# Rows without neighbours: the mean by a matmul instead of a masked copy, in a four-layer graph kernel

## The chip, the cores and the metric

The kernel runs on one core of a Trainium2 chip. Its time is the device time of one execution in microseconds (us). Lower is better. The profile is of one execution; its engines are TensorE (PE; its weight loads, PEld, are shown apart), VectorE (DVE), ScalarE (ACT), GpSimd (POOL) and SyncE (SP).

## The reference: what is computed

Eight graphs of 1024 nodes with 64 features share one adjacency matrix. Four layers follow each other, each as x = x + layer(relu(layernorm(x)), adj): an attention layer with ELU, a mean over neighbours with a linear part, a softmax per feature over neighbours, and an attention layer with ReLU. A node without neighbours is what the change is about. In the three softmax layers its logits are all the same masked value, so its softmax is flat and it gets the plain mean over all nodes:

```
masked = jnp.where(adj[None, :, :] > 0, e, NEG_INF)
attention = jax.nn.softmax(masked, axis=-1)
h_prime = jnp.matmul(attention, h)
return jax.nn.elu(h_prime)
...
logits = jnp.where(mask[None, :, :, None], logits, jnp.float32(-1000000000.0))
attn = jax.nn.softmax(logits, axis=2)
out = jnp.einsum('bijd,bjd->bid', attn, feat)
```

In the mean layer such a node gets zero from its neighbours.

## The kernel before

An item is one layer of one graph; there are 32, eight for each of the layers ATT0, MEAN, CHAN and ATT3. Each engine has its own program, written out by hand, and semaphores tie them. The function run calls step(a, b, m, f, half) once for each item and once more. In one step item a gets its layer norm and projection, item b its operands, item m its large matmuls and item f its finish. So four items are in work at a time, and half picks one of two buffers.

What happens in a step of an attention layer, by engine:

- TensorE. main_M works the 1024 output rows in eight tiles i of 128. Each tile takes 48 matmuls in ATT0 and ATT3: for each of eight source blocks j, three with the weights C (tile hits, edges of one sign of the logit) and three with miss (also tile hits, the others). The three moving operands top, rest and low are one f32 value cut into three bf16 parts, each 65 columns wide, the 65th giving the denominator. Tile 0 waits for C in four pairs of blocks (c_done). Between tiles stand the small jobs: mxt_B (L998) after tile 1, mbc_B (L1014, L1015) after tile 2, tr_A (L967) after tile 4, proj_A (L983) after tile 6 and s1_A (L990) after tile 7.
- ScalarE. below_B writes eight sign masks (L829) for item b, evac_M scales and copies four PSUM banks of item m (L852), hT_A and hp_A (L776) take item a's transpose and projection out of PSUM. Its queue is in order, and in it hp_A of item a stands right ahead of the last two masks of item b.
- VectorE. miss_B (L440) and cmp_B (L448) turn the masks, a pair of blocks at a time, into miss and C. top_B, rest_B and low_B make the three parts. diff_half (L506) adds the two halves of the sums into num.

The mean over all nodes is made by mbc_B or mxt_B as a PSUM block that stands on all 128 partitions. hm_B (L433) scales it into hm. The vector lone is 1.0 for a node without neighbours. The function fill writes the mean over the rows of num in which lone is set (L520), and rden_F adds lone to the denominator (L529), so that a row without neighbours is divided by 1:

```
v.copy_predicated(num[:, par, :, 0:D], spread(lone[:].bitcast(I32), D), along(hm[:, par]))\
    .then_inc(S["filled_done"], 1)
...
v.tensor_tensor(den[:], num[:, par, :, D], lone[:], ALU.add).then_inc(S["den_done"], 1)
```

MEAN has no fill. CHAN takes 24 matmuls a tile, 128 columns wide, with the weights maskT; its denominators get lone in the copy out of PSUM (L858), which stays. Ahead of the loop, the setup transposes the adjacency matrix, counts neighbours with 64 matmuls of one column (L1130), spreads the parameter rows over the partitions (L1134) and turns the counts into lone (L742, L744).

Of the kernel before, what the change touches and what calls it, by code (L numbers as in the profile page):

```python
# [5 lines left out]
ALU = mybir.AluOpType  # L6
# [3 lines left out]
I32 = mybir.dt.int32  # L10
# [30 lines left out]
def build(nc, x_in, adj_in, w_in, out):  # L41
# [4 lines left out]
    VQ = 2 * V  # L46
    CH = T // 2
    PAIR = 2
    PAIRS = T // PAIR
    NR = 6  # L50

    with ExitStack() as ctx:
        def sb(name, shape, dt=F32):
            return ctx.enter_context(nc.sbuf_tensor(name, shape, dt))
# [61 lines left out]
        hsum = sb("hsum", [P, 2])  # L116
        hm = sb("hm", [P, 2, D])
        z08 = sb("z08", [P, T])
# [16 lines left out]
        num = sb("num", [P, 2, T, VQ])  # L135
        den = sb("den", [P, T])
        rden = sb("rden", [P, T, D])
# [18 lines left out]
        DEG = 2 * VQ  # L156

        def mask_bank(t):
            return acc[:, t % CH].bitcast(BF16).rearrange("p (j i) -> p j i", i=P)

# [3 lines left out]
            ab_done e1_done ln1_done feat_done sc_done smb_done shift_done  # L164
            smx_done mxt_done mcol_done diag_done mbc_done hm_done z08_done pre_done ex_done
            vq_done below_done c_done miss_done scm_done ee_done chE_done topcopy_done top_done rest_done low_done main_done
            diff_done den_done rden_done att_done filled_done en_done em1_done
            conv_done conv_relu_done osum_done ocent_done osq_done oss_done ovar_done orstd_done
# [9 lines left out]
        def avg_item(l, b):  # L178
            return B * (0, 0, 1, 2)[l] + b + 1
# [55 lines left out]
        def _(sync):  # L235
# [11 lines left out]
            for half in range(2):  # L247
# [18 lines left out]
        def _(pool):  # L266
# [14 lines left out]
            pool.wait_ge(S["ident_g"], 1)  # L281
            g.tensor_copy(identb[:], ident[:]).then_inc(S["identb_g"], 1)

            def rstd_A(a):
# [50 lines left out]
        def _(dve):  # L335
# [181 lines left out]

            def fill(f, par):

                v.copy_predicated(num[:, par, :, 0:D], spread(lone[:].bitcast(I32), D), along(hm[:, par]))\  # L520
                    .then_inc(S["filled_done"], 1)

            def rden_F(f, par):
                if not f:
                    return
                if f[0] in ATT:
                    n = att_item(*f)
                    dve.wait_ge(S["diff_done"], 2 * n)
                    v.tensor_tensor(den[:], num[:, par, :, D], lone[:], ALU.add).then_inc(S["den_done"], 1)  # L529
                    fill(f, par)  # L530
                    dve.wait_ge(S["den_done"], n)
                    v.reciprocal(rden[:, :, 0], den[:]).then_inc(S["rden_done"], 1)
                if f[0] == CHAN:
                    v.reciprocal(rden[:], num[:, par, :, D:2 * D]).then_inc(S["rden_done"], 1)  # L534
                if f[0] == MEAN:
                    dve.wait_ge(S["conv_relu_done"], f[1] + 1)
                    v.tensor_reduce(osum[:], sr[:], AX_X, ALU.add).then_inc(S["osum_done"], 1)

            def att_F(f, par):
                if not f:  # L540
                    return
                if f[0] != MEAN:
                    r = spread(rden[:, :, 0], D) if f[0] in ATT else rden[:]
                    dve.wait_ge(S["rden_done"], avg_item(*f))
                    dve.wait_ge(S["filled_done"], avg_item(*f))
                    if f[0] != ATT0:
# [43 lines left out]
            def step(a, b, m, f, half):  # L590
# [3 lines left out]
                if b and b[0] in ATT:  # L594
# [4 lines left out]
                    if not from_chan:  # L599
                        rden_F(f, other)  # L600
                    else:
                        fill(f, other)
                    var_A(a)
# [22 lines left out]
                elif b and from_chan:  # L626
                    sum_A(a)
                    cent_A(a)
                    diff_F(f, other)
                    fill(f, other)  # L630
                    var_A(a)
# [10 lines left out]
                else:  # L642
# [5 lines left out]
                    rden_F(f, other)  # L648
                    if f and f[0] == CHAN:
                        fill(f, other)  # L650
                    diag_B(b)
# [80 lines left out]
            for k in range(PAIRS):  # L732
                miss_B((0, 0), 0, k)
            for k in range(PAIRS):
                cmp_B((0, 0), 0, k)
# [4 lines left out]
            v.tensor_copy(b0[:], par_rows[:, NR * D + 1:NR * D + 2])  # L740
            dve.wait_ge(S["deg_ps"], 1)
            v.tensor_copy(deg[:], acc[:, CH - 1, DEG:DEG + T]).then_inc(S["deg_sb"], 1)  # L742
            dve.wait_ge(S["deg_sb"], 1)
            v.tensor_scalar(lone[:], deg[:], 0.0, None, ALU.is_equal)  # L744
            v.tensor_scalar(some[:], deg[:], 0.0, None, ALU.is_gt)
# [11 lines left out]
        def _(act):  # L757
# [192 lines left out]
            maskT_part(7)  # L950
            s1_A((0, 1))
            run(act, step)


        @block.tensor
        def _(pe):
# [47 lines left out]
            def mbc_B(b, par):  # L1004
# [12 lines left out]
                last.then_inc(S["mbc_done"], 1)  # L1017

            def main_M(m, par, i):

# [14 lines left out]
                if i == T - 2 and very_first(m):  # L1035
                    pe.wait_ge(S["deg_sb"], 1)
                cuts = (upper(top[:, par]), upper(rest[:, par]), low[:, par])
                rowt = slice(i * P, (i + 1) * P)
                if l in ATT:

                    for j in range(T):
                        if i == 0 and j % PAIR == 0:
                            pe.wait_ge(S["c_done"], PAIRS * (att_item(*m) - 1) + j // PAIR + 1)
                        for s_ in range(3):
                            mm(acc[:, c, o:o + V], C[:, par, j, rowt], cuts[s_][:, j, 0:V],  # L1045
                               start=(j == 0 and s_ == 0), stop=False)
                        for s_ in range(3):
                            last = mm(acc[:, c, o + V:o + VQ], miss[:, par, j, rowt], cuts[s_][:, j, V:VQ],  # L1048
                                      start=False, stop=(j == T - 1 and s_ == 2))
                else:  # L1050
                    for j in range(T):
                        for s_ in range(3):
                            last = mm(acc[:, c, o:o + w], maskT[:, j, rowt], cuts[s_][:, j, 0:w],  # L1053
                                      start=(j == 0 and s_ == 0), stop=(j == T - 1 and s_ == 2))
# [104 lines left out]
```

## Time and profile before

| what | value |
| --- | --- |
| time, median of 3 runs | 524.29 us |
| lowest, highest | 523.53, 529.41 us |
| the profiled execution | 529.05 us |
| its span, first to last instruction | 527.2 us |
| mean granted TensorE clock | 0.946 of full speed |
| TensorE busy | 456.0 us, 9940 matmuls |
| TensorE weight loads busy | 427.4 us |
| VectorE busy | 442.2 us, 837 instructions |
| ScalarE busy | 340.8 us, 739 instructions |
| GpSimd busy | 112.8 us, 95 instructions |

The span is 1.85 us shorter than the execution's own time. Busy times are sums over the span; since matmuls are pipelined, a busy TensorE isn't one at its peak. By the trace the setup takes the first 46 us or so, ATT0 runs to about 158 us, MEAN to 240 us, CHAN to 383 us, and ATT3 to the end.

### The profile page before, as it was taken

The numbers are of one execution on the slowest core, as the hardware profiler recorded it, in microseconds if no ns is written. First come the engines' busy times: TensorE is split into PE (matmuls) and PEld (weight loads), VectorE is DVE, ScalarE is ACT, GpSimd is POOL, SyncE is SP. The second block draws the span as 40 slices with busy tenths as digits, with TensorE's granted clock in tenths as the row PEclk, the third lists the DMA queues.
The fourth block names the chain that finished last, engine by engine and source line by source line (L and its number), as shares of the span: only waits on it lengthen the run. The fifth ranks groups of instructions, "written<-read, shape, count | busy, mean of one in ns | idle before, by whom it ended". The sixth has DMA issues, their size and how long they took to land.

```text
span 527.2 us, 21839 instructions
## 1 busy us (share of the span) xinstructions
PE 456.0 (86%) x9940; PEld 427.4 (81%) x9940; DVE 442.2 (84%) x837; ACT 340.8 (65%) x739; POOL 112.8 (21%) x95
## 2 busy tenths in 40 slices
PE   1669999999989987785886998989989799999995
PEld 1458889988889886784786998989979689988895
DVE  3698999999986687887679888889699989999882
ACT  1564889888883654465555566753777578787851
POOL 2201112122122255543321111111101202222000
PEclk9967999999998998999699798999999899999999
DMA  7600010011122222341101111101101111110112
GB/s 247 249 11 2 4 22 11 16 22 24 23 44 43 44 42 43 54 71 22 21 2 21 21 23 21 22 2 22 22 1 24 23 42 42 44 25 22 43 44 62
DMA packets 10364, 20.37 MB, mean 39 GB/s; under 512 B 2720, under 2 KB 2720, under 8 KB 9760
## 3 DMA queue, kind: packets, MB, share of 16 engines
q0 software_dynamic: 5616, 10.23, 11.3%
q1 hardware_dynamic: 3600, 4.52, 2.5%
q10 hardware_dynamic: 1056, 4.23, 2.1%
q8 instruction: 78, 1.28, 1.0%
q14 instruction: 14, 0.11, 0.1%
HBM read 6.65 MB, written 2.10 MB: 17 GB/s over the span
## 4 chain that ended last, share of the span: by engine, by line
DVE 35%; PE 33%; ACT 17%; issue 6%; POOL 1%; ACTq 0%; DVEq 0%; POOLq 0%
PE acc L1045 9%; PE acc L1048 8%; PE acc L1053 7%; ACT below L829 6%; PE pj L983 5%; DVE hits L440 4%; DVE hits L448 4%; DVE rden L534 4%; DVE rest L485 3%; DVE low L493 3%; ACT h L795 2%; PE tp L967 1%; DVE var L362 1%; DVE cent L355 1%; DVE lnsum L347 1%
## 5 line engine op out<-in xcount | busy, mean ns | idle before, releaser
L1045 PE MATMUL acc<-top,hits 128*128 128x65 bf16 x1024 | 193.4, 195 | 14.5 <-DVE hits L448 14.5
L1045 PE MATMUL acc<-rest,hits 128*128 128x65 bf16 x1024 | 193.2, 196 | 0.0
L1048 PE MATMUL acc<-low,hits 128*128 128x65 bf16 x1024 | 193.2, 194 | 0.0
L1048 PE MATMUL acc<-rest,hits 128*128 128x65 bf16 x1024 | 193.1, 195 | 0.0
L1048 PE MATMUL acc<-top,hits 128*128 128x65 bf16 x1024 | 193.0, 194 | 0.0
L1045 PE MATMUL acc<-low,hits 128*128 128x65 bf16 x1024 | 192.9, 194 | 0.0
L1053 PE MATMUL acc<-top,maskT 128*128 128x64 bf16 (+1 forms) x1024 | 145.7, 212 | 5.3 <-DVE low L493 5.3
L1053 PE MATMUL acc<-rest,maskT 128*128 128x64 bf16 (+1 forms) x1024 | 145.4, 212 | 0.0
L1053 PE MATMUL acc<-low,maskT 128*128 128x64 bf16 (+1 forms) x1024 | 145.2, 210 | 0.0
L829 ACT ACTIVATE below<-s1bc,hp 128x1024 int8<-128x1024 f32 x128 | 142.3, 1140 | 0.3 <-DVE smx L395 0.2
L1045 PEld LDWEIGHTS acc<-top,hits 128*128 128x128 fp8e4 x1024 | 101.3, 99 | 26.7 <-DVE hits L448 16.3
L288 POOL TENSOR_TENSOR rstd<-vare,mhalf 128x8 f32<-128x8 f32 x32 | 60.8, 1901 | 249.7 <-DVE vare L364 249.7
L1053 PEld LDWEIGHTS acc<-top,maskT 128*128 128x128 fp8e4 x1024 | 99.7, 100 | 8.1 <-DVE low L493 5.7
L1045 PEld LDWEIGHTS acc<-rest,hits 128*128 128x128 fp8e4 x1024 | 100.4, 98 | 0.8
L1048 PEld LDWEIGHTS acc<-low,hits 128*128 128x128 fp8e4 x1024 | 100.7, 98 | 0.0
L1045 PEld LDWEIGHTS acc<-low,hits 128*128 128x128 fp8e4 x1024 | 100.5, 98 | 0.0
L1053 PEld LDWEIGHTS acc<-rest,maskT 128*128 128x128 fp8e4 x1024 | 99.5, 100 | 0.8 <-issue 0.2
L1048 PEld LDWEIGHTS acc<-rest,hits 128*128 128x128 fp8e4 x1024 | 100.1, 98 | 0.0
L1048 PEld LDWEIGHTS acc<-top,hits 128*128 128x128 fp8e4 x1024 | 99.8, 97 | 0.0
L1053 PEld LDWEIGHTS acc<-low,maskT 128*128 128x128 fp8e4 x1024 | 99.1, 99 | 0.0
L321 POOL DMA_DIRECT2D x<-dx x31 | 27.9, 900 | 138.1 <-DVE dx L551 53.4
L763 ACT ACTIVATE sq<-cent 128x512 f32<-128x512 f32 x32 | 20.2, 630 | 51.5 <-DVE cent L355 51.4
(142 smaller groups left out, 937.4 us busy)
## 6 DMA issues: line engine op xcount, KB each, us to landing
x<-dx POOLq DMA_DIRECT2D x31, 256.0 KB, 3.3
hits<-in_adj ACTq DMA_DIRECT2D x4, 1024.0 KB, 8.7
x<-betas POOLq DMA_DIRECT2D x8, 256.0 KB, 3.3
out_x<-x SPq DMA_DIRECT2D x8, 256.0 KB, 2.6
x<-in_x SPq DMA_DIRECT2D x1, 1536.0 KB, 14.8
x<-in_x SPq DMA_DIRECT2D x2, 256.0 KB, 2.9
betas<-in_L_gnn_ln_beta SPq DMA_DIRECT2D x1, 256.0 KB, 25.4
acol<-in_L_gnn_a ACTq DMA_DIRECT2D x4, 0.2 KB, 2.5
```

Source lines behind the costliest of these rows:

```text
L288: g.tensor_tensor(rstd[:], vare[:], mhalf[:], ALU.pow).then_inc(S["ln_rstd"], 1)
L321: g.dma_start(out=x[:, b], in_=dx[:, par], accum_op=ALU.add).then_inc(S["x_done"], 16)
L440: v.tensor_tensor(words(miss[:, par, js]), words(below[:, js]), words(maskT[:, js]), ALU.bitwise_and)\
L448: v.tensor_tensor(words(C[:, par, js]), words(miss[:, par, js]), words(maskT[:, js]), ALU.bitwise_xor)\
L485: v.tensor_tensor(rest[:, par, :, 0:w], top[:, par, :, 0:w], upper(top[:, par])[:, :, 0:w], ALU.subtract).then_inc(S["rest_done"], 1)
L534: v.reciprocal(rden[:], num[:, par, :, D:2 * D]).then_inc(S["rden_done"], 1)
L763: s.activation(sq[:], cent[:], ACT.Square, scale=float(D) ** -0.5).then_inc(S["ln_sq"], 1)
L829: s.activation(below[:, j], s1bc[:], ACT.Sign, bias=hp[:, par, j, 1:2]).then_inc(S["below_done"], 1)
L983: last = mm(pj[:, t // 2, o:o + g], hT[:, t], w[:, 0:g], start=True, stop=True)
L1045: mm(acc[:, c, o:o + V], C[:, par, j, rowt], cuts[s_][:, j, 0:V], start=(j == 0 and s_ == 0), stop=False)
L1048: last = mm(acc[:, c, o + V:o + VQ], miss[:, par, j, rowt], cuts[s_][:, j, V:VQ], start=False, stop=(j == T - 1 and s_ == 2))
L1053: last = mm(acc[:, c, o:o + w], maskT[:, j, rowt], cuts[s_][:, j, 0:w], start=(j == 0 and s_ == 0), stop=(j == T - 1 and s_ == 2))
```

## The change

Rows without neighbours no longer get the mean by a copy. One more matmul in each row tile adds it to the sums in PSUM, between the last C matmuls and the last miss matmuls of a tile (ahead of the last block's in CHAN). Its weights are lone3, in which the row of tile i that says which nodes are without neighbours stands on partitions 0, 64 and 96, and zeros between. Its moving operand is mean3, which holds the mean's upper bf16 part on partition 0, the next part on partition 64 and the last one on partition 96, 65 columns wide with 1.0 in the 65th on partition 0, so that the denominator also gets its 1. It contracts over 97 partitions.

```
-                if f and f[0] != MEAN:
-                    dve.wait_ge(S["filled_done"], avg_item(*f))
-                v.tensor_scalar(hm[:, par], pj[:, 1, MEANS:MEANS + D], 1.0 / N, None, ALU.mult).then_inc(S["hm_done"], 1)
+                n = avg_item(*b)
+                if n < 3:
+                    dve.wait_ge(S["zero_done"], 2)
+                v.tensor_scalar(mean3[:, par, 0:D], pj[:, 1, MEANS:MEANS + D], 1.0 / N, None, ALU.mult).then_inc(S["hm_done"], 1)
+                for q, before, after in ((PARTS[1], "hm_done", "mid_done"), (PARTS[2], "mid_done", "mean3_done")):
+                    dve.wait_ge(S[before], n)
+                    part = mean3[q:P, par:par + 1, 0:D]
+                    v.tensor_tensor(part, part, upper(part), ALU.subtract).then_inc(S[after], 1)
...
-            def fill(f, par):
-
-                v.copy_predicated(num[:, par, :, 0:D], spread(lone[:].bitcast(I32), D), along(hm[:, par]))\
-                    .then_inc(S["filled_done"], 1)
...
-                    v.tensor_tensor(den[:], num[:, par, :, D], lone[:], ALU.add).then_inc(S["den_done"], 1)
-                    fill(f, par)
-                    dve.wait_ge(S["den_done"], n)
-                    v.reciprocal(rden[:, :, 0], den[:]).then_inc(S["rden_done"], 1)
+                    dve.wait_ge(S["diff_done"], 2 * att_item(*f))
+                    v.reciprocal(rden[:, :, 0], num[:, par, :, D]).then_inc(S["rden_done"], 1)
...
+            def lone_M(m, par, i):
+
+                c, o = i // 2, i % 2 * VQ
+                w = V if m[0] in ATT else D
+                if i == 0:
+                    pe.wait_ge(S["mean3_done"], avg_item(*m))
+                if i == 0 and very_first(m):
+                    pe.wait_ge(S["lone3_in"], 16 * 3)
+                k = PARTS[2] + 1
+                mm(acc[:, c, o:o + w], lone3[0:k, i], upper(mean3[0:k, par:par + 1, 0:w])[:, 0], start=False, stop=False)
```

The other calls of fill go too. The setup gets a new path for lone3: VectorE makes lone ahead of its four cmp_B, TensorE transposes it, ScalarE copies it to SBUF in bf16, SyncE stores it in device memory, waits for that, and reads it back three times.

```
+            sync.wait_ge(S["lonet_done"], 1)
+            sync.dma_start(lone_rows, lonet[:]).then_inc(S["lonedram_done"], 16)
+            sync.wait_ge(S["lonedram_done"], 16)
+            sync.wait_ge(S["zero_done"], 1)
+            for q in PARTS:
+                sync.dma_start(lone3[q:q + 1].rearrange("o t p -> o (t p)"), lone_rows.rearrange("(o t) p -> o (t p)", o=1))\
+                    .then_inc(S["lone3_in"], 16)
...
+            act.wait_ge(S["lonet_ps"], 1)
+            s.activation(lonet[:], lonet_bank, ACT.Copy).then_inc(S["lonet_done"], 1)
...
+            pe.wait_ge(S["lone_done"], 1)
+            nc.tensor.transpose(lonet_bank, lone[:], ident[:]).then_inc(S["lonet_ps"], 1)
             pe.wait_ge(S["row_in"], ROW_IN)
             mm(acc[:, CH - 2, 0:NR * D + 2], ones[0:1, :], rows[:], start=True, stop=True).then_inc(S["rows_ps"], 1)
             run(pe, step)
```

VectorE in the third step of ATT0, from the end of one item's sums to the means of the next, before:

```order
93 L506 TENSOR_TENSOR num<-acc,num 128x4x65
94 L529 TENSOR_TENSOR den<-num,lone 128x8
95 L520 COPY_PREDICATED num<-lone,hm 128x8x64
96 L532 RECIPROCAL rden<-den 128x8
...
106 L421 TENSOR_SCALAR pre<-z 128x8
107 L433 TENSOR_SCALAR hm<-pj 128x64
108 L370 SCALAR_TENSOR_TENSOR h<-cent,rstd 128x512
109 L465 SCALAR_TENSOR_TENSOR vq<-ex 128x8
```

The same place in the changed kernel:

```order
97 L527 TENSOR_TENSOR num<-acc,num 128x4x65
98 L544 RECIPROCAL rden<-num 128x8
...
108 L437 TENSOR_SCALAR pre<-z 128x8
109 L450 TENSOR_SCALAR mean<-pj 128x64
110 L454 TENSOR_TENSOR mean<-mean 64x64
111 L454 TENSOR_TENSOR mean<-mean 32x64
112 L386 SCALAR_TENSOR_TENSOR h<-cent,rstd 128x512
113 L486 SCALAR_TENSOR_TENSOR vq<-ex 128x8
```

Two instructions are gone behind the sums, and two small ones stand behind the scaled mean, ahead of h and vq.

TensorE at the end of the first row tile in the changed kernel (before, the rows are the same without L1036):

```order
65 L1064 MATMUL acc<-top,hits 128x65
66 L1064 MATMUL acc<-rest,hits 128x65
67 L1064 MATMUL acc<-low,hits 128x65
68 L1036 MATMUL acc<-mean,lone 128x65
69 L1069 MATMUL acc<-top,hits 128x65
```

One matmul is added in each row tile of ATT0, CHAN and ATT3.

SyncE behind the loads of the setup in the changed kernel, with its waits:

```order
16 L257 DMA betas<-in_L_gnn_ln_beta 128x8x64
17 L260 DMA lone_rows<-lonet 8x128 [waits lonet_done]
18 L264 DMA lone<-lone_rows 1x1024 [waits zero_done,lonedram_done]
19 L264 DMA lone<-lone_rows 1x1024 x2
20 L272 DMA out_x<-x 128x512 [waits x_done] x7
```

Four transfers stand ahead of those of the output.

## Rows read from the trace of the kernel before

**Rows 1.** Busy time by stretch: start:end, length, engines, then TensorE's clock, DMA share, GB/s

```profile
41.00:46.20 5.20, 5.20 (x96) 5.18 (x96) 5.03 (x16) 0.00 (x0) 0.00 (x0) 0.50 0.01 3
...
94.50:110.50 16.00, 15.54 (x412) 14.50 (x409) 15.51 (x34) 14.12 (x25) 3.14 (x2) 1.00 0.11 20
...
462.00:478.00 16.00, 15.54 (x407) 14.50 (x409) 14.89 (x33) 13.07 (x24) 3.08 (x2) 1.00 0.15 36
```

**Rows 2.** Chain that ended last, in ATT3: start us, us, what

```profile
459.48 1.00 PE pj L983 x8
...
463.94 0.70 DVE hits L448
...
475.40 1.00 PE pj L983 x8
```

**Rows 3.** The same chain, in ATT0

```profile
93.61 0.66 DVE cent L355
...
99.72 0.12 ACT ex L818
...
109.61 0.66 DVE cent L355
```

**Rows 4.** Instructions of ScalarE, then VectorE, in ATT0, in order of time

```profile
105.32 2.17 ACT L829 ACTIVATE below<-s1bc,hp 128x1024 int8<-128x1024 f32 x2
...
107.53 0.69 DVE L440 TENSOR_TENSOR hits<-below,maskT 128x512 int32<-128x512 int32 x1
```

**Rows 5.** Chain that ended last, in CHAN

```profile
290.85 9.38 PE acc L1053 x120
```

**Rows 6.** Groups by line: engine, operation, count, busy us, mean ns, idle before

```profile
L1045 PE MATMUL acc<-top,hits 128*128 128x65 bf16 x1024 | 193.4, 195 | 14.5 <-DVE hits L448 14.5
...
L1045 PEld LDWEIGHTS acc<-low,hits 128*128 128x128 fp8e4 x1024 | 100.5, 98 | 0.0
...
L520 DVE COPY_PREDICATED num<-lone,hm 128x512 f32<-128x512 int32 x24 | 18.1, 753 | 3.9 <-ACT num L858 3.9
...
L1106 PEld LDWEIGHTS acc<-identb,mask 128*128 128x128 bf16 x64 | 5.2, 153 | 4.6 <-DVE mask L701 4.5
...
L529 DVE TENSOR_TENSOR den<-num,lone 128x8 f32<-128x8 f32 x16 | 2.7, 166 | 0.5
```

**Rows 7.** VectorE in order of time, the last item's finish

```profile
522.53 0.74 DVE L520 COPY_PREDICATED num<-lone,hm 128x512 f32<-128x512 int32 x1
523.16 0.19 DVE L532 RECIPROCAL rden<-den 128x8 f32<-128x8 f32 x1
```

**Rows 8.** VectorE in order of time, turn from CHAN to ATT3

```profile
402.01 0.21 DVE L433 TENSOR_SCALAR hm<-pj 128x64 f32<-128x64 f32 x1
402.15 0.68 DVE L370 SCALAR_TENSOR_TENSOR h<-cent,rstd 128x512 f32<-128x512 f32 x1
```

**Rows 9.** ScalarE, then VectorE, in a CHAN step, in order of time

```profile
316.37 0.63 ACT L763 ACTIVATE sq<-cent 128x512 f32<-128x512 f32 x1 [1.90 <-DVE cent L355]
...
317.04 0.69 DVE L362 TENSOR_REDUCE var<-sq 128x8 f32<-128x512 f32 x1
```

**Rows 10.** TensorE in order of time: transposes in the setup, then a tile in ATT0

```profile
20.10 1.02 PE L1106 MATMUL acc<-identb,mask 128*128 128x128 bf16 x14
...
91.22 0.20 PE L1045 MATMUL acc<-rest,hits 128*128 128x65 bf16 x1
...
92.27 0.19 PE L1048 MATMUL acc<-low,hits 128*128 128x65 bf16 x1
```

**Rows 11.** Setup, in order of time: TensorE's two, then VectorE's

```profile
39.45 1.65 PE L1134 MATMUL acc<-rows,ones 1*128 1x386 f32 x2
41.02 0.23 PE L1045 MATMUL acc<-top,hits 128*128 128x65 bf16 x1
...
40.03 2.49 DVE L448 TENSOR_TENSOR hits<-hits,maskT 128x512 int32<-128x512 int32 x4
```

**Rows 12.** DMA issues: count, KB each, us to landing

```profile
acol<-in_L_gnn_a ACTq DMA_DIRECT2D x4, 0.2 KB, 2.5
```

More of the change, by code:

```diff
@@ L47, in build @@
     CH = T // 2
+    PARTS = (0, 64, 96)
     PAIR = 2
@@ L116, in build @@
         hsum = sb("hsum", [P, 2])
-        hm = sb("hm", [P, 2, D])
+        mean3 = sb("mean3", [P, 2, V])
+        lonet = sb("lonet", [T, P], BF16)
+        lone3 = sb("lone3", [P, T, P], BF16)
+        lone_rows = nc.dram_tensor("lone_rows", [T, P], BF16).ap()
         z08 = sb("z08", [P, T])
@@ L135, in build @@
         num = sb("num", [P, 2, T, VQ])
-        den = sb("den", [P, T])
         rden = sb("rden", [P, T, D])
@@ L156, in build @@
         DEG = 2 * VQ
+        lonet_bank = acc[0:T, CH - 1, DEG + T:DEG + T + P]
         def mask_bank(t):
@@ L164, in build @@
             ab_done e1_done ln1_done feat_done sc_done smb_done shift_done
-            smx_done mxt_done mcol_done diag_done mbc_done hm_done z08_done pre_done ex_done
+            smx_done mxt_done mcol_done diag_done mbc_done hm_done mid_done mean3_done zero_done lone_done lonet_ps lonet_done lonedram_done lone3_in z08_done pre_done ex_done
             vq_done below_done c_done miss_done scm_done ee_done chE_done topcopy_done top_done rest_done low_done main_done
-            diff_done den_done rden_done att_done filled_done en_done em1_done
+            diff_done rden_done att_done en_done em1_done
             conv_done conv_relu_done osum_done ocent_done osq_done oss_done ovar_done orstd_done
@@ L282, in _ @@
             g.tensor_copy(identb[:], ident[:]).then_inc(S["identb_g"], 1)
+            g.memset(mean3[:], 0.0)
+            g.memset(lone3[:], 0.0).then_inc(S["zero_done"], 1)
+            pool.wait_ge(S["zero_done"], 1)
+            g.memset(mean3[0:1, :, D:V], 1.0).then_inc(S["zero_done"], 1)
             def rstd_A(a):
@@ L544, in att_F @@
                     dve.wait_ge(S["rden_done"], avg_item(*f))
-                    dve.wait_ge(S["filled_done"], avg_item(*f))
                     if f[0] != ATT0:
@@ L600, in step @@
                         rden_F(f, other)
-                    else:
-                        fill(f, other)
                     var_A(a)
@@ L629, in step @@
                     diff_F(f, other)
-                    fill(f, other)
                     var_A(a)
@@ L648, in step @@
                     rden_F(f, other)
-                    if f and f[0] == CHAN:
-                        fill(f, other)
                     diag_B(b)
@@ L733, in _ @@
                 miss_B((0, 0), 0, k)
+            dve.wait_ge(S["deg_ps"], 1)
+            v.tensor_copy(deg[:], acc[:, CH - 1, DEG:DEG + T]).then_inc(S["deg_sb"], 1)
+            dve.wait_ge(S["deg_sb"], 1)
+            v.tensor_scalar(lone[:], deg[:], 0.0, None, ALU.is_equal).then_inc(S["lone_done"], 1)
             for k in range(PAIRS):
@@ L740, in _ @@
             v.tensor_copy(b0[:], par_rows[:, NR * D + 1:NR * D + 2])
[L741 to L744, printed above, removed]
             v.tensor_scalar(some[:], deg[:], 0.0, None, ALU.is_gt)
@@ L1035, in main_M @@
                 if i == T - 2 and very_first(m):
-                    pe.wait_ge(S["deg_sb"], 1)
+                    pe.wait_ge(S["lonet_done"], 1)
                 cuts = (upper(top[:, par]), upper(rest[:, par]), low[:, par])
@@ L1046, in main_M @@
                                start=(j == 0 and s_ == 0), stop=False)
+                        if j == T - 1:
+                            lone_M(m, par, i)
                         for s_ in range(3):
@@ L1051, in main_M @@
                     for j in range(T):
+                        if l == CHAN and j == T - 1:
+                            lone_M(m, par, i)
                         for s_ in range(3):
```

2 lines of the change are left out of this document (removed).

## The prediction

> **What bounds the kernel now.** I read three views: busy time by stretch, to find where the time goes, then the chain of waits, for what ends last in a step, and then the instructions in order, for what stands right behind or beside that chain.
>
> By stretch, a step of an attention layer takes 16.0 us, and both TensorE (15.54) and VectorE (15.51 in ATT0, 14.89 in ATT3) look full [rows 1]. Shares don't tell which one sets the step. The chain does. In ATT3 it goes round once in 16 us: the projection (L983) of item a on TensorE, then ScalarE, which takes it out of PSUM and only then makes the last two masks of item b, then VectorE's last miss and C (L440, L448), then TensorE's matmuls from tile 0's seventh block up to the next projection. The projections start at 459.48 and 475.40, which is 15.92 us apart [rows 2]. Of that, TensorE's stretch is the part from 464.6, when the last C is there, to 476.4, the end of the projection: 11.8 us. I call this ring the TensorE ring. Anything that TensorE issues inside it moves the step.
>
> In ATT0 the chain of waits runs elsewhere: from the layer norm's cent on VectorE to ScalarE, on ScalarE up to ex, back to VectorE, and there up to the next cent, 93.61 to 109.61, again 16.00 us [rows 3]. I call it the VectorE ring. But the other ring is right beside it: the last two masks end at 105.32 + 2.17 = 107.49, and the miss that needs them starts at 107.53 [rows 4]. So in ATT0 both rings are as good as equal, with at most some 0.05 us between them. What is added to either is added to the step, and what is taken from one alone gives nothing.
>
> CHAN's inner steps go round through VectorE, GpSimd and ScalarE, with TensorE partly beside; the entry into CHAN and its last steps pass through TensorE's tiles [rows 5]. MEAN is hardly touched.
>
> **Part 1, VectorE in a step.** Removed in the attention layers: den (166 ns) and fill (753 ns) [rows 6]. Such instructions overlap a little: in the last item's finish the fill starts at 522.53 and the reciprocal behind it at 523.16, so the fill takes 0.63 of the queue, and den some 0.08 more, together 0.71 us [rows 7]. Added are two subtractions of 64 columns, each waiting for the one before. The nearest row is hm itself, 64 columns in 0.21 us, with the next instruction 0.14 behind it when there is no wait [rows 8]. With a wait the whole 0.21 and some 0.03 count, so from hm to h it is 0.24 + 0.24 + 0.14 = 0.62 in place of 0.14: 0.48 more. Net, VectorE has 0.23 us less to do in a step.
>
> Where does that lie? Both edits stand between cent and vq. There the VectorE ring runs on ScalarE to ex at 99.72 [rows 3], and VectorE works beside it. The 0.23 us come off the part that hides. What is late next is ex, unchanged. So the removal is worth nothing in a step of ATT0, and nothing in ATT3, where the ring is TensorE's. In a CHAN step the fill stands between cent and var, but var waits for ScalarE's sq, which runs 316.37 to 317.00, and starts at 317.04 [rows 9]: with the fill gone VectorE waits there instead. I book nothing for it, and for the subtractions nothing either, since VectorE sits idle behind them until ScalarE's part of top is there.
>
> Two places are different. After the last item nothing hides the finish, so its 0.71 us is a gain: -0.7 [rows 7]. At the turn from CHAN to ATT3 the chain stays on VectorE through hm, h and vq [rows 8], for two items, while the fill there is hidden by ScalarE: 2 x 0.48 = +1.0 (bounds 0 and 1.0). In the step before the last one VectorE waits for TensorE while the fill would run, and ex covers half of the subtractions: +0.25.
>
> **Part 2, the added matmuls.** How much one costs isn't in the trace, so I bound it. If it goes at the pace of its neighbours, it is (92.27 - 91.22) / 34 = 31 ns, from 35 starts in a row [rows 10]. Its weights are bf16, and those of its neighbours fp8. The bf16 transposes of the setup are the only matmuls with bf16 weights: fourteen in 1.02 us, of which the last takes 226 ns or so, thus (1.02 - 0.23) / 13 = 61 ns each [rows 10]. That is with 128 columns streamed and not 65, so 61 is an upper end if the load hides at all behind a neighbour. If it doesn't hide, add to 31 the difference of the two weight loads, 153 - 98 = 55 ns: 86 ns [rows 6]. The load of bf16 is visibly longer, and the neighbour it could hide behind lasts only 31. I take the middle of the first two, 46 ns, and keep 31 and 86 for the range.
>
> The Trainium skill (TensorE: Matmul & The Clock Gate, section on weight-path perf modes) says that a fast weight load reads four fp8 or two bf16 elements at a time. By that, 128 bf16 columns are 64 cycles, as an estimate from that page, which 65 streamed columns would hide, and the cost would be the 31 ns; the sum would be 2 us lower. The same page's section on LDWEIGHTS puts a plain load of 128 columns at 107 ns, by which the sum would be some 7 us higher; the 61 ns pace of the transposes speaks against it here [rows 10].
>
> How many count? In the TensorE ring those of tiles 0 to 6, since the projection stands behind tile 6: seven a step. ATT0 has seven such rings and then its last item, whose eight tiles are all on the chain since MEAN follows on TensorE: 7 x 7 + 8 = 57. ATT3 has six rings (items 0 to 5), two matmuls in the step of item 6, which VectorE ends, and eight in the last item, which runs alone: 42 + 2 + 8 = 52. Together 109 x 46 ns = **+5.0 us**. The cover that could swallow them is TensorE's idle time before the last C, about 1 us a step [rows 6], but that idle time is the ring itself coming round and not slack.
>
> In CHAN about 20 lie on the chain (two stretches of 120 matmuls, as the one at 290.85 [rows 5], and the last item with its surroundings): 20 x 46 ns = 0.9, less 0.1 where a fill stood behind the last sums. **+0.8**.
>
> **Part 3, the setup.** This is the step that I am least sure of. The first tile now needs lone3 before its last block. VectorE gets to lone behind its four L440, which end at 40.03 [rows 11], plus 0.48 for the first item's subtractions, since VectorE is without a gap there; deg and lone take 0.35: 40.9. Transposing takes TensorE some 0.3, ScalarE's copy 0.3: 41.5. A small transfer lands 2.5 us after its issue [rows 12], so the store is in at 44.0. Only then are the three reads issued, about 0.35 apart, and the third lands at 44.0 + 0.7 + 2.5 = 47.2. TensorE now starts the first tile at 41.02 + 0.48 + 1.4, because the spreading of the rows (1.65 us, from 39.45 [rows 11]) is queued behind the transpose that waits for lone: 42.9. At 5.22 / 95 = 55 ns each (the clock was 0.50, the lower level of 1.2 GHz [rows 1]) the 45 matmuls ahead of the new one end at 45.4. Before, they ended at 43.5. So TensorE stands idle from 45.4 to 47.2 and is 3.7 us late. Queued behind it are all of the first item's sums, and with them the first projection, on which the first ring starts; the trace has TensorE busy without a gap from there to it, so nothing absorbs it. An idle TensorE may also see its full clock later: at 31 in place of 55 ns that is 24 ns for each matmul, and I add 0.5 for twenty of them. **+4.2 us**, with 1.9 (the transfers are early) and 7 (each transfer 0.7 longer, the clock late by some 80 matmuls) as bounds.
>
> **The sum.** 4.2 + 5.0 + 0.8 + 1.0 + 0.25 - 0.7 = +10.6 us. Against the profiled execution's 529.05 (span 527.2 and 1.85 around it) that gives 539.6. That execution was 4.8 above the median, and I take the change as the same on both: 524.29 + 10.6 = **534.9 us**. With all the low ends it is 534.9 - 1.9 (31 ns) - 2.3 - 1.0 = 529.7, with all the high ends 534.9 + 5.2 (86 ns) + 2.8 = 542.9.
>
> **Rivals.**
>
> 1. *The added matmuls are free.* TensorE waits for C 14.5 us in all, about 1 us in each step [rows 6], and eight matmuls are 0.25 to 0.7 us. If the idle time were slack, part 2 would go: 534.9 - 5.8 = 529.1. Against it: the chain of waits in ATT3, which has TensorE's whole stretch on it [rows 2]. For it: in ATT0 the chain runs on VectorE [rows 3], and if only that layer had slack, the sum would lose 57 x 46 ns = 2.6 and give 532.3. Chance 0.14, with 529.1.
>
> 2. *VectorE decides, and the kernel gets faster.* If VectorE is what paces the attention steps (it is busy 15.51 of 16.0 [rows 1]), each of some 14 steps is 0.23 us shorter, -3.2, and with the last finish -0.7. This wins only if the store and loads of the setup land before 43.5 or so, or the first step takes up their delay. Then it is 524.29 - 3.9 = 520.4. Place: the stretch between cent and vq. It decides if ScalarE's part there ends before VectorE's; the trace has ex end last. Chance 0.07.
>
> 3. *The setup costs far more.* If TensorE comes out of its wait at the lower clock and stays there for most of the first item, some 250 matmuls cost 24 ns more, +6, and the transfers' 1.4 more: 542.3. Chance 0.09.
>
> 4. *The change doesn't do what it says*, in that the fill's time was never on VectorE's path and the matmul's isn't either, and the setup's wait is covered: no change, 524.3. Chance 0.03.
>
> The forecast itself has 0.67. About 1% (5.2 us) is what a measurement of this kernel can tell from no change, given its spread of 523.53 to 529.41. Slower by over 1% is above 529.5: nearly all of the forecast, rival 3 and a third of rival 1, 0.66 + 0.09 + 0.04 = 0.79. Within 1%: the rest of rival 1, the forecast's low end, rival 4 and a part of rival 2, 0.16. Faster by over 1%, below 519.05: 0.05, from rival 2. The range leaves out rivals 2 and 4 and the far high end: 527 to 541.
>
> **What would show each step.** The TensorE ring: in the changed trace a step of ATT0 and of ATT3 takes 16.0 + 7 x 46 ns = 16.3 us (16.2 to 16.6). VectorE in ATT0 has a longer idle time before the last L440 and before vq. The pace: between the start of the new matmul and that of its neighbours 31 to 86 ns. The setup: TensorE idle for about 1.8 us at 45 us, released by a DMA. The end: 0.7 us less from the last sum to the last output. I am wrong if the ATT0 step stays at 16.0, if the new matmul costs far from 46 ns, or if the first item's delay is taken up before its projection.

## The result and the profile after

The changed kernel takes 533.85 us (median of 4 runs, 533.57 to 534.86) and the one before 524.06 us (median of 4, 523.53 to 529.41). The ratio is 1.0167, with a 95% interval from 1.0099 to 1.0234. So it is slower, by 9.8 us at the medians, and the forecast was 534.9. The total is nearly the forecast's, but the mechanism in ATT0 isn't, and neither are the sizes of most terms.

The two profiled executions differ by less, 531.7 against 527.2 us of span. The profile before is of a slower execution of that kernel: one of its MEAN steps takes 11.9 us where the same step takes 10.2 in the changed kernel, with the clock at 0.92 there. I took a second profile of the kernel before, called b_again below, and compare with that. Its span is 523.2 us, so the difference to explain is 8.5 us.

Busy time by stretch in the changed kernel, one step each of ATT0 and ATT3 (they answer to [rows 1]):

```profile
95.20:111.60 16.40, 15.98 (x420) 14.87 (x417) 15.46 (x35) 14.15 (x24) 3.14 (x2) 1.00 0.11 19
468.90:485.20 16.30, 15.87 (x417) 14.73 (x414) 14.86 (x32) 13.02 (x22) 3.10 (x2) 1.00 0.15 36
```

TensorE's busy time grew from 15.54 to 15.98 us in a step of ATT0 and VectorE's fell only from 15.51 to 15.46, though the masked copy is gone. In ATT0 the chain that ended last runs like this in the changed kernel (start us, us, what; it answers to [rows 3]):

```profile
95.26 0.67 DVE cent L371
...
96.48 2.19 ACT below L835 x2
...
98.69 0.70 DVE hits L461
...
99.42 0.69 DVE hits L469
100.11 0.15 DVE z L433
...
100.61 0.14 DVE mean L450
...
100.77 0.23 DVE mean L454
...
101.03 0.22 DVE mean L454
...
101.28 0.69 DVE h L386
101.97 0.07 DVE vq L486
...
111.63 0.66 DVE cent L371
```

The ring is still 16.37 us long in place of 16.00, and it is still VectorE's. But it leaves ScalarE earlier: at the first two masks (below, L835), not at ex. The first miss (L461) waits for them, and behind it come z, the mean, the two subtractions and h, all on the chain. Where the freed time went stands in VectorE's own rows just ahead of that miss (start us, us, operation; in brackets the idle time and who ended it):

```profile
96.28 0.20 DVE L544 RECIPROCAL rden<-num 128x8 f32<-128x8 f32 x1
96.61 0.69 DVE L378 TENSOR_REDUCE var<-sq 128x8 f32<-128x512 f32 x1
...
98.69 0.69 DVE L461 TENSOR_TENSOR hits<-below,maskT 128x512 int32<-128x512 int32 x1 [0.41 <-ACT below L835]
```

VectorE gets to the miss 0.4 us early and waits. Sq, too, now keeps var waiting a little. In the kernel before, fill and den filled exactly this time. There the first two masks ended at 94.83 + 2.17 = 97.00, and VectorE's miss started at 97.03 without a gap ahead of it (ScalarE's row, then VectorE's):

```profile
94.83 2.17 ACT L829 ACTIVATE below<-s1bc,hp 128x1024 int8<-128x1024 f32 x2
...
97.03 0.69 DVE L440 TENSOR_TENSOR hits<-below,maskT 128x512 int32<-128x512 int32 x1
...
99.00 0.68 DVE L370 SCALAR_TENSOR_TENSOR h<-cent,rstd 128x512 f32<-128x512 f32 x1
99.86 0.17 DVE L465 SCALAR_TENSOR_TENSOR vq<-ex 128x8 f32<-128x8 f32 x1 [0.18 <-ACT ex L818]
```

The miss starts 3.46 us after cent before and 3.47 us in the changed kernel. From it to vq it was 2.83 us and is 3.20 now, and that is the whole growth of the step.

From the start of the mean to the start of h it is 0.76 us (100.52 to 101.28 in VectorE's rows), against 0.14 before [rows 8]: 0.62 more, where I had worked out 0.48. The added matmul, in contrast, costs no more than its neighbours (groups by line; count, busy us, mean ns):

```profile
L1036 PE MATMUL acc<-mean,lone 97*128 97x65 bf16 (+1 forms) x192 | 37.9, 198 | 0.0
L1036 PEld LDWEIGHTS acc<-mean,lone 97*128 97x128 bf16 x192 | 18.8, 98 | 0.0
```

The weight load of 98 ns is that of the fp8 neighbours [rows 6]. In the first tile of the setup the starts around it are 55 ns apart, like all there:

```profile
44.94 0.24 PE L1064 MATMUL acc<-low,hits 128*128 128x65 bf16 x1
45.00 0.25 PE L1036 MATMUL acc<-mean,lone 97*128 97x65 bf16 x1
45.05 0.25 PE L1069 MATMUL acc<-top,hits 128*128 128x65 bf16 x1
```

These rows also show the setup: TensorE doesn't stop for lone3 at all. SyncE's rows say why (issue and length of the store, then of the three reads):

```profile
41.35 0.30 SPq L260 DMA_DIRECT2D lone_rows<-lonet  x1
42.53 0.83 SPq L264 DMA_DIRECT2D lone<-lone_rows  x3
```

The reads are issued 1.18 us after the store, so the store was in by then, and the new matmul starts at 45.00, so the reads, the last issued at 43.1, were in within 1.9 us.

This table has the start of cent for some items (it marks a step), in the second profile of the kernel before, in the changed kernel, and the difference.

| item | stage | before (b_again) | changed | difference | added since the row above |
| --- | --- | --- | --- | --- | --- |
| 2 | end of setup | 45.28 | 46.13 | 0.85 | 0.85 |
| 9 | end of ATT0 | 158.07 | 161.92 | 3.85 | 3.00 |
| 17 | end of MEAN | 246.77 | 250.92 | 4.15 | 0.30 |
| 24 | end of CHAN's inner steps | 357.88 | 362.05 | 4.17 | 0.02 |
| 28 | in ATT3, behind the turn | 429.26 | 436.12 | 6.86 | 2.69 |
| 31 | last item of ATT3 | 477.12 | 485.21 | 8.09 | 1.23 |
| | span | 523.2 | 531.7 | 8.5 | 0.41 |

### The profile page after: what moved, and what is told of

It reads as the page before. It is cut to its first block, busy times and chain, and to the rows that moved or that the text cites. A ratio compares the mean times of both kernels' runs of the same rounds, so it can differ in the third digit from the quotient of the medians.

```text
span 531.7 us, 22243 instructions
## 1 busy us (share of the span) xinstructions
PE 460.4 (87%) x10133; PEld 431.2 (81%) x10133; DVE 440.1 (83%) x845; ACT 341.7 (64%) x740; POOL 112.2 (21%) x98
## 4 chain that ended last, share of the span: by engine, by line
DVE 40%; PE 31%; ACT 14%; issue 6%; POOL 1%; ACTq 0%; DVEq 0%; POOLq 0%
PE acc L1064 9%; PE acc L1069 8%; ACT below L835 5%; DVE hits L461 5%; PE acc L1076 5%; DVE hits L469 5%; PE pj L991 4%; DVE rden L546 4%; DVE rest L506 3%; DVE low L514 3%; ACT h L801 2%; DVE h L386 2%; PE tp L975 2%; DVE cent L371 1%; DVE lnsum L363 1%
## 5 line engine op out<-in xcount | busy, mean ns | idle before, releaser
L835 ACT ACTIVATE below<-s1bc,hp 128x1024 int8<-128x1024 f32 x128 | 142.5, 1141 | 0.3 <-DVE smx L411 0.2
L304 POOL TENSOR_TENSOR rstd<-vare,mhalf 128x8 f32<-128x8 f32 x32 | 58.9, 1840 | 242.8 <-DVE vare L380 242.8
L1076 PEld LDWEIGHTS acc<-rest,maskT 128*128 128x128 fp8e4 x1024 | 98.3, 99 | 0.8
L1076 PEld LDWEIGHTS acc<-low,maskT 128*128 128x128 fp8e4 x1024 | 97.9, 98 | 0.0
L461 DVE TENSOR_TENSOR hits<-below,maskT 128x512 int32<-128x512 int32 x64 | 43.7, 686 | 10.9 <-ACT below L835 10.3
```

What stands on the lines that cost most here:

```text
L304: g.tensor_tensor(rstd[:], vare[:], mhalf[:], ALU.pow).then_inc(S["ln_rstd"], 1)
L461: v.tensor_tensor(words(miss[:, par, js]), words(below[:, js]), words(maskT[:, js]), ALU.bitwise_and)\
L835: s.activation(below[:, j], s1bc[:], ACT.Sign, bias=hp[:, par, j, 1:2]).then_inc(S["below_done"], 1)
```

## The experiments

Two theories for the steps of ATT0 and ATT3, which grew from 16.00 to 16.37 us. Theory T is the prediction's: the added matmuls lengthen TensorE's ring. Theory V: the two subtractions lengthen VectorE's, since they stand behind the first masks and the removed copy stood ahead of them. The step is read as the distance of two starts of cent.

### The kernel before, a second time (b_again)

No edit. 

> The kernel before once more, for a second profile of it, because its first profiled execution took 4.8 us more than its median. Both theories expect about 524 us, attention steps of 16.0 us, and the missing 4.8 us at the places where the first profile has two stretches longer than the changed kernel's: a MEAN step of 11.86 us in place of 10.2 and the entry into CHAN of 19.27 in place of 18.0.

525.07 us in one run, with a span of 523.2. The attention steps are 16.00 us. The MEAN step in question takes 10.21 us in place of 11.86, and its stretch has the full granted clock (first the second profile, then, in a fence of its own, the first one):

```profile
201.30:211.60 10.30, 8.49 (x206) 7.87 (x205) 8.64 (x16) 5.65 (x15) 5.48 (x5) 1.00 0.32 57
```

```profile
202.00:213.90 11.90, 10.07 (x209) 9.07 (x208) 8.62 (x16) 5.64 (x15) 5.44 (x5) 0.92 0.27 48
```

The number of matmuls is about the same, 206 and 209, and TensorE is busy 1.6 us longer in the first profile. The entry into CHAN takes 18.42 us in place of 19.27. The end of the setup moves too: cent of item 2 starts at 45.28, and at 45.93 in the first profile. So two executions of one kernel differ by 4.0 us in all, and by 0.65 us in the setup alone.

### The copy alone (e3_fill_off)

```
             def fill(f, par):
-                v.copy_predicated(num[:, par, :, 0:D], spread(lone[:].bitcast(I32), D), along(hm[:, par]))\
-                    .then_inc(S["filled_done"], 1)
+                return
```

> The kernel before without its masked copy, so rows without neighbours stay zero; den stays. It measures what the removal alone is worth. The prediction's view (the copy is hidden behind ScalarE or TensorE): attention steps stay at 16.0 us, and only the last finish is 0.6 us shorter, 523.5 us in all. Rival (VectorE paces the steps): each of some 14 attention steps loses 0.64 us, about 515 us.

525.28 us (10 runs, 522.28 to 528.85), beside 524.98 for the kernel before on that chip; ratio 0.9972 (0.9932 to 1.0011). The steps of ATT0 are 16.00 us (15.99 to 16.01), as before. The copy, 753 ns long [rows 6] and run 24 times, is worth nothing that the measurement can tell from no change. The last stretch, from cent of item 31 to the end, is 0.6 us shorter (45.5 against 46.1), as foreseen. In CHAN, though, two of the inner steps take 15.45 and 15.44 us where the same steps take 15.38 before: var now waits for sq there, and all behind it is 0.07 us later. The rival, 515 us, is out.

### Subtractions without the matmuls (e2_no_matmul)

```
-                        if j == T - 1:
-                            lone_M(m, par, i)
...
+                    v.tensor_tensor(den[:], num[:, par, :, D], lone[:], ALU.add).then_inc(S["den_done"], 1)
+                    dve.wait_ge(S["den_done"], att_item(*f))
+                    v.reciprocal(rden[:, :, 0], den[:]).then_inc(S["rden_done"], 1)
```

> The changed kernel without the added matmuls, with the addition of lone to the denominator back (so that a row without neighbours gives zero and nothing infinite; the mean is left out). Subtractions and the setup's new path stay. Theory V (the two subtractions behind the masks' first pair lengthen VectorE's ring): attention steps stay at 16.3 to 16.4 us, and the total is within 1.5 us of the changed kernel's 533.9. Theory T, that of the prediction (the added matmuls lengthen TensorE's ring): the steps fall back to 16.0, and the total to about 527.

532.04 us (4 runs); ratio 1.011 (1.007 to 1.015). The steps of ATT0 are 16.35 us. Theory T's 16.0 and 527 us are out. The subtractions alone make nearly the whole step of the changed kernel. I had expected the total within 1.5 us of it, and it is 1.8 below. Its chain runs over the same places as the changed kernel's:

```profile
98.54 0.70 DVE hits L462
...
100.62 0.23 DVE mean L455
...
100.88 0.22 DVE mean L455
...
101.13 0.69 DVE h L387
```

### Matmuls without the subtractions (e1_no_subs)

```
-                v.tensor_scalar(mean3[:, par, 0:D], pj[:, 1, MEANS:MEANS + D], 1.0 / N, None, ALU.mult).then_inc(S["hm_done"], 1)
-                for q, before, after in ((PARTS[1], "hm_done", "mid_done"), (PARTS[2], "mid_done", "mean3_done")):
...
+                v.tensor_scalar(mean3[0:64, par, 0:D], pj[0:64, 1, MEANS:MEANS + D], 1.0 / N, None, ALU.mult).then_inc(S["hm_done"], 1)
```

> The changed kernel without the two subtractions; the lower two parts of the mean are left out (their partitions hold zeros). The added matmuls and the setup stay. Theory V: the attention steps fall to what TensorE's ring takes, 16.0 + 7 x 31 ns = 16.2 us or less, and the total to about 529. Theory T with the matmuls as the whole cause (52 ns each): the steps stay at 16.37 and the total at 533.9.

526.6 us (10 runs, 525.91 to 529.12); ratio 1.0021 (1.0001 to 1.0042). The total is 2.4 us below the 529 I had put down, and two places show it. The setup ends early here: cent of item 2 starts at 44.91, even ahead of b_again's 45.28, and that of item 3 15.71 us later against 15.62. That is within the 0.65 us by which two executions of the kernel before differ. And the entry into MEAN, items 10 and 11, runs at the full clock and takes 19.9 us, where b_again has 0.92 of it and takes 21.6, 1.7 us less at the full granted clock; whether the edit brings that clock, the runs don't tell (rows of the two in this order):

```profile
159.10:179.00 19.90, 19.23 (x552) 18.68 (x548) 13.19 (x25) 10.89 (x29) 6.23 (x6) 1.00 0.25 43
```

```profile
158.10:179.60 21.50, 20.63 (x544) 20.11 (x541) 14.66 (x29) 11.08 (x29) 7.14 (x6) 0.92 0.23 40
```

The steps of ATT0 alternate between 16.17 and 16.24, 0.21 more than before, and 7 x 31 ns is 0.22. The chain has moved to TensorE's ring, in ATT0 too, as the prediction said it would:

```profile
103.49 0.99 PE pj L987 x8
104.51 0.61 ACT hp L778
105.12 2.08 ACT below L831 x2
107.23 0.70 DVE hits L457
107.95 0.70 DVE hits L465
```

So both mechanisms exist. Alone, the matmuls make the step 0.21 longer and the subtractions 0.35; together it is 0.37. The two rings run beside each other, so the longer one counts and the shorter one hides behind it.

### Each matmul twice (e4_two_matmuls)

```
                         if j == T - 1:
                             lone_M(m, par, i)
+                            lone_M(m, par, i)
```

> As e1_no_subs (no subtractions, lower parts of the mean left out), with each added matmul of the attention layers issued twice, which doubles mean and denominator alike. If an added matmul lies on TensorE's ring at the pace of its neighbours, the attention steps grow by another 7 x 31 ns, from 16.2 to 16.4 us, and the total by about 105 x 31 ns = 3.3, to 530. Rival (the first one cost its 0.2 us for its place or its kind of weights, not for its columns): the steps stay at 16.2 and the total at 526.6.

531.55 us in one run; the steps of ATT0 are 16.41 (16.40 to 16.42), so a second matmul costs as much as the first, 0.2 us a step or 30 ns each. The total rose by 5.0 (its span is 529.7, that of e1_no_subs 524.8) and not by 3.3: the other 1.7 are the entry into MEAN, which has b_again's clock of 0.92 here and takes 21.6 us again.

### The subtractions on GpSimd (e5_pool_parts)

```
+            def parts_B(b, par, a, f):
...
+                for q, before, after in ((PARTS[1], "hm_done", "mid_done"), (PARTS[2], "mid_done", "mean3_done")):
+                    pool.wait_ge(S[before], n)
+                    part = mean3[q:P, par:par + 1, 0:D]
+                    g.tensor_tensor(part, part, upper(part), ALU.subtract).then_inc(S[after], 1)
```

> The whole changed kernel, with the two subtractions on GpSimd in place of VectorE; nothing is left out. If the subtractions cost what they cost because of their place in VectorE's queue, the steps are those of e1_no_subs, 16.2 us, and the total about 527. Rival (they are slow on GpSimd, delay its rstd and with it h, or hold up VectorE): steps of 16.4 or more, total of 530 and above.

528.74 us (10 runs); ratio 1.0055 (1.0022 to 1.0087). The steps are 16.24 and 16.19, as in e1_no_subs, so it is the place in VectorE's queue that costs. Of the 9.8 us about 5 come back with nothing left out; 1.5 of them lie at the entry into MEAN, which has the full clock here (19.9 us against 21.4). The total is 2.1 above e1_no_subs and the profiled span 2.7. By the starts of cent 1.1 of that is the end of the setup (45.98 against 44.91 for item 2), 0.4 the step behind it, 0.7 CHAN and 0.4 the turn to ATT3. The 1.1 isn't shown to be a cost of the edit: the first profile of the kernel before has item 2 at 45.93 too.

### Both rings cut, with the change (e7_pool_order) and without it (e8_before_order)

```
-                elu_F(f)
                 ex_B(b, other)
+                elu_F(f)
...
-                hp_A(a, half)
-                below_B(b, other, 6, T)
+                if b and b[0] in ATT:
+                    below_B(b, other, 6, T)
+                    hp_A(a, half)
+                else:
+                    hp_A(a, half)
```

> As e5_pool_parts, with two moves on ScalarE in the attention steps: the projection is taken out of PSUM behind the last two masks (which cuts TensorE's ring), and ex goes ahead of the two ELU activations (which shortens VectorE's ring on ScalarE). If these two rings set the steps, those of ATT0 fall to 15.5 to 15.8 us and those of ATT3 to 15.0 to 15.6, and the total to 517 to 521. Rival (something else is right behind, the mean's way over TensorE or the transpose's wait for h): steps of 16.0 or more, total of 524 or more.

> The kernel before with the same two moves on ScalarE and nothing else. It tells what the moves give alone, and by e7 less e8 what the change is worth once the rings are cut. If the copy stays hidden in the wait for the first masks, this kernel is as fast as e7_pool_order or faster by the matmuls, 516 to 521. Rival (with the rings cut VectorE itself is the bound, so the copy counts): it is slower than e7_pool_order by up to 0.6 us a step, some 5 us or more.

e7_pool_order takes 522.16 us (10 runs); ratio 0.9933 (0.9902 to 0.9964). e8_before_order takes 517.43 us (4 runs); ratio 0.9824 (0.9752 to 0.9896). The second is the fastest version of this study, and it doesn't have the change in it. Its step of ATT0 is 15.72 us, with VectorE full at last, and the masked copy (L520) is on the chain:

```profile
91.53 0.66 DVE cent L355
92.19 0.35 DVE num L506
...
92.56 0.17 DVE den L529
92.73 0.67 DVE num L520
...
95.01 0.66 DVE hits L440
```

I had put the change behind this kernel by the matmuls only, and e7_pool_order's steps at 15.5 to 15.8. They are 15.90 to 15.95. Its first miss still waits for the masks, and while GpSimd subtracts, VectorE is slower (GpSimd's row, then VectorE's at the same time):

```profile
97.81 1.01 POOL L334 TENSOR_TENSOR mean<-mean 64x64 f32<-64x64 f32 x2 [1.07 <-DVE mean L469]
...
98.18 0.29 DVE L501 SCALAR_TENSOR_TENSOR vq<-ex 128x8 f32<-128x8 f32 x1
...
98.59 0.79 DVE L506 TENSOR_TENSOR top<-hp,vq 128x520 f32<-128x520 f32 x1
```

In e8_before_order the same two take 0.16 and 0.70 us. Together that is 0.22 us, and the steps differ by 0.2. The place fits: vq starts 6.02 us after cent here and 6.03 there, and the second half of top 7.15 and 6.92. The totals differ by 4.7, and ATT0 is the smaller part of it: by the starts of cent the change costs 1.4 us in ATT0, 2.4 in the turn to ATT3 (where the granted clock is 0.95 against 0.98), 0.2 in ATT3's steps and 0.7 in the last stretch.

### The copy once more, with the rings cut (e9_order_fill_off)

The edit of e3_fill_off on e8_before_order. 

> The kernel of e8_before_order (the two moves on ScalarE) without the masked copy; rows without neighbours stay zero. Theory M: VectorE reaches its first miss 0.6 us earlier and waits there for ScalarE's first two masks, which come 3.4 us after cent whatever VectorE does, so the steps of ATT0 stay at 15.7 us, and only the last finish gains 0.6. Rival (with the rings cut the copy is paid in full): steps of 15.1.

518.94 us in one run. The steps of ATT0 stay at 15.72. Though VectorE is without a gap with the copy, taking it away only opens one:

```profile
93.95 0.67 DVE L545 TENSOR_TENSOR att<-num,rden 128x512 f32<-128x512 f32 x1
95.03 0.69 DVE L438 TENSOR_TENSOR hits<-below,maskT 128x512 int32<-128x512 int32 x1 [0.41 <-ACT below L825]
```

The first miss starts, right behind its masks, 3.47 us after cent whether the copy is there or not, and VectorE needs just that long for what stands ahead of it with the copy. Two conditions end at the same time, so removing either one alone gives nothing. The rival, 15.1 us, is out.

### The first miss moved behind the wait (e10_pair_later)

```
-                    miss_B(b, other, 0)
-                    cmp_B(b, other, 0)
                     shift_B(b, other)
                     hm_B(b, f, other)
                     h_A(a, half)
+                    miss_B(b, other, 0)
+                    cmp_B(b, other, 0)
```

> The kernel of e7_pool_order (the whole change, subtractions on GpSimd, two moves on ScalarE) with the first miss and cmp moved behind h, past the wait for the first masks. Nothing is left out. Theory M: what the removed copy freed can now be used, the steps of ATT0 fall from 15.9 to 15.4 to 15.7, where TensorE's own work of about 15.6 is next, and the total to 517 to 519, level with e8_before_order. Rival (VectorE then waits for the mean and the maximum from TensorE, which shift needs, just as long): steps stay at 15.9 and the total at 522.

531.25 us (4 runs); ratio 1.0141 (1.0083 to 1.0199), 9 us slower than e7_pool_order. Theory M's gain didn't come, and it is worse than the rival said as well: the steps are 16.36. VectorE waits twice as long for TensorE's mean as it did for the masks:

```profile
96.73 0.24 DVE L452 TENSOR_SCALAR z<-hp,pj 128x8 f32<-128x8 f32 x1 [0.85 <-PE pj L1041]
```

That is 0.44 us more than the 0.41 us wait in e7_pool_order, and all that the step grew by (15.93 to 16.36). The turn to ATT3 takes 3.9 us more too (75.95 against 72.08), and I haven't broken that down.

## Why the prediction was right or wrong

**The removal is worth nothing in a step: right for the attention steps.** e3_fill_off shows it, and e9_order_fill_off even where VectorE is full. In CHAN it costs 0.07 us a step.

**The subtractions are hidden in a step: wrong, and this is the step of the prediction that failed in ATT0.** I netted 0.71 removed against 0.48 added and set the 0.23 that remained against ScalarE's stretch from cent to ex. But between cent and vq there is a second meeting point, the first miss, which waits for the first two masks. In the kernel before it started at 97.03, right when the masks ended, so the wait wasn't to be seen. The removed work stands ahead of that point and the added work behind it. Ahead, 0.71 us turned into waits. Behind, there was only the slack before vq: 0.18 us of idle time in the trace, and 0.25 in all by the time from h to vq (0.86 before, 0.61 after). The subtractions took 0.62, so 0.37 came through. So two edits on one engine may be netted only if no wait stands between them. With the subtractions alone the step grew by 0.35 (e2_no_matmul).

**The added matmuls lie on TensorE's ring: right as a mechanism, too high in price.** Seven a step, at 31 ns and not 46: the pace of the neighbours, my lower bound. The longer weight load of bf16 that I leaned on (153 ns) belongs to a transpose whose operand is read in steps of eight elements. The new one is contiguous and takes 98; that the step is the reason wasn't tested. The 31 ns are what I had worked out by the fast weight load of the Trainium skill (TensorE: Matmul & The Clock Gate, weight-path perf modes). The load records, 98 ns for fp8 and bf16 alike, don't show the rate of the load itself; a plain load of 107 ns, as in the same page's section on LDWEIGHTS, paid in full would not fit a start every 31 ns. In the changed kernel these 0.21 us a step are hidden behind the longer ring.

**The setup's +4.2: wrong.** It is 0.85 at the end of the setup by the table, where two executions of the kernel before differ by 0.65, so hardly more than chance. I took 2.5 us for a transfer's landing from a small load at the very start [rows 12]. The store's successor was issued 1.18 us after it and the reads were in within 1.9 us, so TensorE never waited. The matmul of the rows did move back, and the first tile starts at 42.53 in place of 41.02 (40.37 in b_again). But cent of item 2 hangs on VectorE's own queue: in both kernels it starts 8.32 us after the first of the setup's four miss instructions. The step behind it takes 0.73 us more than in b_again (16.35 against 15.62), where later ones take 0.37 more, so some 0.4 of the late first tile may stand there.

**The turn's +1.0: too small.** It is 2.69; 2.43 with the subtractions alone (e2_no_matmul) and 1.30 with the matmuls alone (e1_no_subs). The changed kernel's chain passes through both subtractions twice there, as foreseen, and through the mean and the first one a third time (at 369.55), each time at 0.62 and not 0.48. That is 1.2 to 1.9. A part of the rest may be the clock: the granted clock from cent of item 24 to that of item 28 is 0.95 in the changed kernel and 0.98 in both profiles of the kernel before. In the changed kernel's chain the first matmuls of ATT3 run three in 0.17 us, and the later ones three in 0.09:

```profile
397.78 0.35 PE acc L1064 x3
398.12 0.17 PE acc L1069 x3
...
400.65 0.17 PE acc L1064 x3
400.82 0.10 PE acc L1069 x3
```

It happens again at the next item, from 417.89 to 421.3. In b_again it happens at that item only, from 411.31 to 414.6, and its chain doesn't pass through TensorE at ATT3's first matmuls. About 3 us at 55 in place of 31 ns are 1.3 us, as an upper estimate of what the second low stretch costs. No run parts it from the edit, and e1_no_subs and e2_no_matmul have the 0.95 too.

**CHAN's +0.8: too high.** The table's 0.02 is the sum of two changes. The entry took 0.40 less (18.02 against 18.42 us, the granted clock 0.73 and 0.71). From item 18 to 24 it is +0.42: the inner steps take 15.45 to 15.47 us in place of 15.38. They do so without the added matmuls too (15.45 in e2_no_matmul) and with the copy alone removed (e3_fill_off), so it is the removal and not the matmuls.

**The last finish:** the added matmuls and the finish's -0.7 together give +0.41 in the last stretch. The rows show the gain itself: from the last sum to the product it is 0.71 us (527.13 to 527.84) against 1.39 before (521.99 to 523.38).

That the total came out is luck, since errors of opposite signs met. The setup was 3.3 too high. The matmuls, put at 5.0, were mostly hidden behind the subtractions: the kernel takes 1.8 us more with them than without (533.85 against 532.04). And the subtractions, which cost some 6 us over ATT0, the turn and ATT3 (2.7, 2.4 and 1.0 in e2_no_matmul, the clock's part in the turn included), stood in the sum with 1.25 only. The ATT0 step of 16.3 us was met in the same way, at 16.37, but by the subtractions and not by the matmuls.

**The rivals.** Rival 1, free matmuls, is nearly true in the changed kernel's ATT0 (16.35 us a step without them, 16.37 with them) and false by itself: they cost 0.21 a step as soon as the subtractions are gone. Rival 2 named the right engine and the wrong sign. Rivals 3 and 4 didn't come.

## What to carry to other kernels

Cut a queue at its waits before you net what is removed against what is added: what is saved ahead of a wait on another engine is lost there, and what is added behind it is paid in full. A wait that isn't visible may still be there, when both sides arrive within some 0.05 us; look for an operand of another engine that ends just as its reader starts. Where several rings are this close, what gained here was to cut the rings (two moves on ScalarE, with a ratio of 0.9824) and not to make an engine's share smaller.

## What the runs showed of the hardware that I hadn't expected

Two subtractions of 64 columns, each waiting for the last, cost 0.62 us from one neighbour to the other, while each runs 0.22. From the mean to h there are three starts 0.25 us apart, where neighbours without a wait start 0.14 apart: an instruction that waits for its predecessor's semaphore loses the overlap of about 0.08 us as well. So does h, the one behind the pair, and why it does isn't shown; it also starts on another partition than they do. A weight load of bf16 with 97 rows and contiguous columns takes 98 ns, as one of fp8 with 128 rows; one of bf16 with 128 rows and a step of eight takes 153. A store to device memory of 2 KB was followed by its reader's issue after 1.18 us, less than half the 2.5 us that small loads take at the start. And VectorE's instructions ran 0.09 to 0.13 us longer while GpSimd did its two subtractions (e7_pool_order; 0.29 and 0.79 us against 0.16 and 0.70 in e8_before_order).
